# The aim of a threshold search: 9.5 entries over the kept count in place of 8.5

## The chip, the cores and the metric

The kernel runs on one core of a Trainium2 chip. The metric is the device time of one execution in microseconds (us), as the median of several runs. TensorE (PE; its weight loads are PEld), VectorE (DVE), ScalarE (ACT), GpSimd (POOL) and the DMA queues work side by side and are held together by semaphores.

## The reference

The input is 2048 tokens of 1024 numbers, drawn once from a fixed seed. After a layer norm come an attention with 32 query heads of width 32 over 8 key heads, and a feed-forward part with a small router; both are added to the input. What matters here is the mask of the attention. Of the causal scores of a query only the largest survive:

```python
num_remain = max(min(Sq, MIN_REMAIN), Sq - int(Sq * MASK_OUT))   # 205 for Sq = 2048
_, draft_indices = jax.lax.top_k(draft, num_remain)
mask = mask.at[b_idx, h_idx, s_idx, draft_indices].set(0.0)
...
attn = jax.nn.softmax(scores, axis=-1)
```

So each of the 32 x 2048 rows of scores needs the value of its 205th largest entry. The kernel calls this number KEEP.

## The kernel before

Five programs run one after the other: the tokens (layer norm, V, the router's inputs), the router, the heads (K, Q, rotation, and the mean and spread of every row of scores, from moments), the attention, and the output. The attention is the longest. It loops over 8 groups (one key head and its 4 query heads each), and in a group over 16 tiles of 128 queries in the order 0, 3, 5, 7, 9, 11, 13, 15, 14, 12, 10, 8, 6, 4, 2, 1. Tile b has 128(b+1) keys. The loop over groups is a hardware loop, the 16 tiles are unrolled, and four stages of neighbouring tiles overlap.

A row of scores is turned into gaps, the row's maximum minus the score, so the entries to keep are the 205 smallest gaps. For 15 of the 16 tiles (all but tile 0, which has under 205 keys) their limit is searched, for 128 queries and 4 heads at a time:

1. A first threshold comes from the row's mean and spread and a normal tail that is to hold AIM entries; AIM is KEEP + 8.5 (L48, and L1473 for the table of tails).
2. ScalarE counts the gaps under the threshold (`probe`, L1030), and VectorE moves it by the missing number of entries times the expected spacing (`better_guess`, L1144).
3. A second count, and a second move by a secant step, which is left out where the count lies within 4 of AIM (NEAR, L1161).
4. A third count. GpSimd marks the entries under the threshold (`pick_near`), VectorE takes the 8 largest of them from each of 11 parts of the row (`candidates`), and sorts the largest 24 (WINDOW) out of these (`rounds`).
5. If the third count is j over 205, with j from 0 to 23, the j-th of the sorted entries is the limit (`settle`, L1198). A row is marked bad where j lies outside, or where one part holds 8 entries over the limit, so that a ninth may have been lost:

```python
V.tensor_scalar(small[:, 2], small[:, 0], -(WINDOW - 1) / 2, None, ALU.add)
...
step(V.tensor_tensor(small[:, 3], small[:, 1], c, ALU.is_gt))
last = V.scalar_tensor_tensor(bad[:], small[:, 5], (WINDOW / 2) ** 2, small[:, 3], ALU.is_gt, ALU.max)
```

6. `check_flag` (L1223) brings the marks to VectorE's sequencer. For each of the 4 heads with a bad row among its 128 queries it runs `bisect` (L1237), a loop of 31 turns that finds the limit bit by bit for all 128 queries of that head:

```python
with dve.If(found > 0):
    for r in range(R):
        one = dve.value_load(flag[0:1, r:r + 1])
        with dve.If(one > 0):
            bisect(s, r)
```

7. `keep` (L1262) applies the limits to the gaps, from where the transposes and the product with V go on.

So the kernel's time depends on the data at one place: how many times `bisect` runs. All of this is in VectorE's program order; `keep` of the tile stands behind `check_flag`, and the next tile's reading of scores behind `keep`.

Of the kernel before, what the change touches and what calls it, by code (L numbers as in the profile page):

```python
# [38 lines left out]
KEEP = max(min(S, 128), S - int(S * 0.9))  # L39
# [5 lines left out]

ROUNDS = 3
WINDOW = 8 * ROUNDS
AIM = KEEP + 8.5  # L48
NEAR = 4.0
PARTS = 11  # L50
CHUNK = 1024
# [628 lines left out]
def attention_program(nc, qk_d, vt_d, stat_d, at_d, wf, bb, xt_d, zp_d, y_d, ident, ident_bf, causal_bf, bits, ranks, floors, head_rows_d):  # L680
# [7 lines left out]
    with ExitStack() as ctx:  # L688
# [425 lines left out]
        def _(dve):  # L1114
            V = nc.vector
            dve.wait_ge(consts_in, PRIMED + 16 * 7)
            with dve.Fori(0, G) as g:
# [3 lines left out]
                def step(instruction):  # L1121
                    put(instruction)
                    sync()
# [20 lines left out]
                def better_guess(s, n):  # L1144
# [3 lines left out]
                    first, off = miss[:, 0], miss[:, n - 1]  # L1148
                    step(V.tensor_scalar(off, sums[:, s % 2, n - 1], -0.5, AIM - plan.keys[s] / 2, ALU.mult, ALU.add))
                    step(V.tensor_tensor(upd[:, 1], off, guess[:, 1, plan.tile[s]], ALU.mult))  # L1150
# [287 lines left out]
def normal_tail(share):  # L1438

    low, high = -10.0, 10.0  # L1440
    for _ in range(60):
        z = (low + high) / 2
        if math.erfc(z / math.sqrt(2)) / 2 > share:
            low = z
        else:
            high = z
    return z
# [8 lines left out]
def constants():  # L1456
# [12 lines left out]
    for n in range(1, S + 1):  # L1469
        if n < KEEP + WINDOW:  # L1470
            zrow[1, n - 1] = -BIG
        else:
            z = normal_tail(AIM / n)  # L1473
            zrow[0, n - 1] = z
# [50 lines left out]
```

## Time and profile before

| | us |
|---|---|
| median of 3 runs | 5817.07 |
| lowest and highest run | 5805.12, 5820.57 |
| the profiled execution | 5824.95 |
| its span, first to last instruction | 5823.2 |
| VectorE busy in it | 3880.8 |
| TensorE busy | 3902.4 |
| ScalarE busy | 3159.7 |
| GpSimd busy | 1684.9 |

No engine is busy for more than 67% of the span: the attention is a chain that hops between engines, tile after tile. Busy time is summed over the whole program and says little on a single stage; the rows further down are read by group and by tile.

### The profile page before, as it was taken

How to read it: one execution, taken by the hardware profiler on the slowest of the kernel's cores; microseconds unless marked ns; L12 is line 12 of the kernel's file. 1: busy time of each engine (PE TensorE's matmuls, PEld its weight loads, DVE VectorE, ACT ScalarE, POOL GpSimd, SP SyncE). 2: the span in 40 equal slices, each digit the busy share in tenths (PEclk: the TensorE clock that was granted, in tenths of full speed). 3: DMA queues.
4: the chain of work that ended last, by engine and by line, in shares of the span. 5: the costliest groups of instructions: out<-in, count | busy, mean ns of one | idle time of the engine just before them, and what ended most of it. 6: DMA issues, size and time to landing. Idle time of an engine off the chain costs nothing. (4 is left out here: it accounts for less than half of the span.)

```text
span 5823.2 us, 88724 instructions
## 1 busy us (share of the span) xinstructions
PE 3902.4 (67%) x22724; PEld 2210.2 (38%) x22724; DVE 3880.8 (67%) x16089; ACT 3159.7 (54%) x5196; POOL 1684.9 (29%) x1119
## 2 busy tenths in 40 slices
PE   6488887776537754775547667767764477577679
PEld 5344443334324432343224433433442234334434
DVE  2222223888678867886778768868886788688831
ACT  1011112787448744885448657856873487478710
POOL 0000001453224322442224234424431244244300
PEclk8788887667556765676656756765675567666789
DMA  2301011001100010001000110010001000100034
GB/s 93 123 37 44 37 44 49 21 17 33 33 11 17 24 42 15 16 21 44 18 11 17 32 35 21 21 43 21 21 21 42 16 16 21 47 21 16 25 127 137
DMA packets 135205, 210.95 MB, mean 36 GB/s; under 512 B 30265, under 2 KB 97349, under 8 KB 130117
## 3 DMA queue, kind: packets, MB, share of 16 engines
q1 hardware_dynamic: 85510, 154.09, 8.0%
q10 hardware_dynamic: 49120, 50.71, 2.5%
q8 instruction: 175, 2.87, 0.2%
q14 instruction: 400, 3.28, 0.2%
HBM read 151.53 MB, written 53.22 MB: 35 GB/s over the span
## 5 line engine op out<-in xcount | busy, mean ns | idle before, releaser
L882 POOL TENSOR_TENSOR near<-side,gap 128x512 f32<-128x512 fp8e4 (+14 forms) x480 | 1070.6, 2247 | 2236.0 <-DVE gap L1265 1500.8
L1044 ACT ACTIVATE junk<-gap,thr 128x512 fp8e4<-128x512 f32 (+14 forms) x960 | 1204.9, 1255 | 313.9 <-DVE thr L1164 272.4
L912 PE MATMUL at_ps_s<-at_kt,at_qt 32*128 32x512 f32 (+3 forms) x2560 | 979.1, 899 | 416.2 <-DVE gap L1132 374.6
L944 PE MATMUL at_ps_o<-pt,v_sb 128*32 128x128 f32 x8704 | 533.2, 323 | 677.2 <-ACT pt L1028 674.1
L1179 DVE MAX8 cand<-near 128x8 f32<-128x128 f32 (+20 forms) x5280 | 931.7, 252 | 79.5 <-POOL near L882 69.7
L1132 DVE TENSOR_SCALAR_CACHE_REDUCE gap<-at_ps_s 128x1024 f32<-128x1024 f32 (+7 forms) x768 | 670.5, 910 | 342.9 <-PE at_ps_s L919 184.1
L1028 ACT ACTIVATE pt<-at_ps_t 128x512 f32<-128x512 f32 x1088 | 629.0, 593 | 374.6 <-PE at_ps_t L932 374.0
L932 PE MATMUL at_ps_t<-at_id_sb,gap 128*128 128x128 f32 x4352 | 776.8, 317 | 0.0
L1044 ACT ACTIVATE side<-gap,thr 128x512 fp8e4<-128x512 f32 (+14 forms) x480 | 601.1, 1252 | 311.2 <-DVE thr L1169 289.9
L1056 ACT ACTIVATE exps<-gap 128x512 f32<-128x512 f32 (+14 forms) x480 | 529.7, 1150 | 382.1 <-DVE gap L1265 380.8
L1265 DVE SCALAR_TENSOR_TENSOR gap<-gap,cut,exps 128x512 f32<-128x512 f32 (+14 forms) x480 | 653.1, 1415 | 107.7 <-DVE flag L1228 76.0
L868 POOL TENSOR_SCALAR gap<-gap,row_max 128x1792 f32<-128x1792 f32 (+15 forms) x512 | 594.1, 1177 | 212.7 <-DVE row_max L1141 212.7
L912 PEld LDWEIGHTS at_ps_s<-at_kt,at_qt 32*128 32x128 f32 x2560 | 336.4, 290 | 820.4 <-DVE gap L1132 538.7
L932 PEld LDWEIGHTS at_ps_t<-at_id_sb,gap 128*128 128x128 f32 x4352 | 545.4, 159 | 228.6 <-issue 215.4
L985 PE MATMUL at_ps_x<-f_weights,f_xt 128*128 128x128 f32 x2048 | 471.9, 424 | 192.4 <-ACT share L1074 192.4
L944 PEld LDWEIGHTS at_ps_o<-pt,v_sb 128*32 128x32 f32 x8704 | 184.7, 117 | 951.5 <-ACT pt L1028 904.5
L985 PEld LDWEIGHTS at_ps_x<-f_weights,f_xt 128*128 128x128 f32 x2048 | 445.2, 329 | 207.3 <-issue 207.3
L1190 DVE MAX8 best<-cand 128x8 f32<-128x88 f32 x1440 | 254.3, 239 | 26.3 <-DVE cand L1179 9.8
L969 PE MATMUL at_ps_x<-at_id_sb,rden 128*4 128x128 f32 x128 | 46.5, 364 | 304.6 <-DVE rden L1276 303.3
L1395 PE MATMUL o_ps<-wo_sb,o_at 128*128 128x512 f32 x512 | 223.0, 599 | 19.8 <-DMA wo_sb<-wo 19.8
L532 PE MATMUL ps_p<-h_xt,w_sb 128*128 128x512 f32 x512 | 225.7, 594 | 0.0
L1194 DVE MATCH_REPLACE8 cand<-best,cand 128x88 f32<-128x88 f32 x960 | 214.1, 234 | 0.0
(167 smaller groups left out, 3632.5 us busy)
## 6 DMA issues: line engine op xcount, KB each, us to landing
f_xt<-xt_d SPq DMA_DIRECT2D x128, 512.0 KB
qk_d<-qk SPq DMA_DIRECT2D x16, 1024.0 KB, 3.9
xin<-x SPq DMA_DIRECT2D x16, 512.0 KB, 4.0
xt_d<-xt ACTq DMA_DIRECT2D x16, 512.0 KB, 2.7
h_xt<-xt_d ACTq DMA_DIRECT2D x4, 2048.0 KB, 14.2
w_sb<-wqk SPq DMA_DIRECT2D x8, 1024.0 KB, 6.7
at_kt<-qk_d SPq DMA_DIRECT2D x8, 1024.0 KB, 6.7
at_qt<-qk_d SPq DMA_DIRECT2D x128, 64.0 KB, 2.8
```

The costliest lines, as they stand in the source:

```text
L868: nc.gpsimd.tensor_scalar(gap_of(s, r, n), gap_of(s, r, n), -1.0, row_max[:, s % 2, r:r + 1], ALU.mult, ALU.add).then_inc(gap_ready, 1)
L882: nc.gpsimd.tensor_tensor(near[:, r % 2, 0:n], side[:, r, 0:n], gap_of(s, r, n), ALU.mult).then_inc(near_ready, 1)
L912: mm = pe.matmul(ps_s[:, ch % 2, k:k + w], qt[rows, s % 4], kt[rows, k0 + k:k0 + k + w], start=True, stop=not diagonal, skip_group_check=True)
L932: mm = pe.transpose(ps_t[:, b % 2, bass.ts(r, P)], gap_of(s, r, plan.keys[s])[:, bass.ts(j, P)], id_sb[:])
L944: mm = pe.matmul(ps_o[HD * r:HD * (r + 1), 0:P], v_sb[:, j], pt[:, b % 2, bass.ts(r, P)], start=(j == 0), stop=(j == plan.tile[s]), skip_g ...
L985: pe.matmul(into, f_xt[:, t % 2, c], f_weights[:, c], start=(c == 0), stop=False, skip_group_check=True)
L1028: nc.scalar.activation(pt[:, b % 2], ps_t[:, b % 2], ACT.Copy).then_inc(pt_ready, 1)
L1044: nc.scalar.activation(signs, gap_of(s, r, N), ACT.Sign, bias=thr[:, s % 3, r:r + 1], scale=-ODD, accum_out=sums[:, s % 2, n, r:r + 1], sa ...
L1056: nc.scalar.activation(exp_of(s, r, N), gap_of(s, r, N), ACT.Exp, scale=-1.0).then_inc(exp_ready, 1)
L1132: V.tensor_scalar(gap_of(s, r, plan.keys[s])[:, k0:k0 + n], ps_s[:, ch % 2, 0:n], SCALE, None, ALU.mult, ALU.max, accum_out=part_max[:, r, ...
L1179: last = V.max(cand[:, r, p], near[:, r % 2, p * N // PARTS:(p + 1) * N // PARTS])
L1265: V.scalar_tensor_tensor(gap_of(s, r, N), gap_of(s, r, N), cut[:, s % 2, r:r + 1], exp_of(s, r, N), ALU.is_le, ALU.mult, accum_out=den[:, ...
```

## The change

One constant is another. It enters the kernel as an immediate of L1149 and through the table `zrow` of the first guesses (L1473), which the host makes. No instruction is added, removed or moved.

```diff
 ROUNDS = 3
 WINDOW = 8 * ROUNDS
-AIM = KEEP + 8.5
+AIM = KEEP + 9.5
 NEAR = 4.0
 PARTS = 11
```

The places where it is used:

```python
step(V.tensor_scalar(off, sums[:, s % 2, n - 1], -0.5, AIM - plan.keys[s] / 2, ALU.mult, ALU.add))
...
z = normal_tail(AIM / n)
```

## Rows read from the trace of the kernel before

**Rows 1.** The page's head: span, and busy us (share) xinstructions of each engine.
```profile
span 5823.2 us, 88724 instructions
PE 3902.4 (67%) x22724; PEld 2210.2 (38%) x22724; DVE 3880.8 (67%) x16089; ACT 3159.7 (54%) x5196; POOL 1684.9 (29%) x1119
```
**Rows 2.** Instructions of L1243: count, ns min/median/max, first and last start.
```profile
L1243 DVE MEMSET f_bits<- x4: 59/59/59, 1585.2 to 4485.5; 128x1 int32 x4
```
**Rows 3.** Instructions on the tile f_try, same columns, shapes last.
```profile
L1248 DVE TENSOR_TENSOR f_try<-f_bits,bits_sb x124: 158/160/161, 1585.7 to 4555.3; 128x1 int32<-128x1 int32 x124
L1249 DVE TENSOR_SCALAR_CACHE_REDUCE near<-gap,f_try x124: 745/879/1547, 1585.9 to 4555.5; 128x512 f32<-128x512 f32 x62, 128x768 f32<-128x768 f32 x31, 128x1280 f32<-128x1280 f32 x31
```
**Rows 4.** Instructions of L1219, which runs once in each group, same columns.
```profile
L1219 DVE TENSOR_SCALAR cut<-cut,floor_sb x8: 229/229/231, 1486.7 to 5565.7; 128x4 f32<-128x4 f32 x8
```
**Rows 5.** Windows from L1219 to L1219, groups 1 to 7: length, busy (x), PEclk, DMA.
```profile
1486.74:2101.15 614.41, 365.42 (x2382) 209.58 (x2382) 473.35 (x2035) 378.94 (x613) 210.55 (x139) 0.64 0.08 24
2101.15:2705.30 604.15, 366.69 (x2382) 209.21 (x2382) 465.08 (x2035) 378.89 (x613) 210.50 (x139) 0.65 0.08 24
2705.30:3336.77 631.47, 365.67 (x2382) 209.90 (x2382) 489.93 (x2036) 378.86 (x613) 210.53 (x139) 0.64 0.07 23
3336.77:3876.07 539.30, 365.38 (x2382) 209.80 (x2382) 421.95 (x1847) 378.78 (x613) 210.51 (x139) 0.66 0.09 27
3876.07:4415.38 539.31, 371.92 (x2382) 212.51 (x2382) 422.03 (x1847) 378.78 (x613) 210.48 (x139) 0.65 0.09 27
4415.38:5026.38 611.00, 366.51 (x2382) 209.01 (x2382) 465.05 (x2036) 378.95 (x613) 210.54 (x139) 0.64 0.08 24
5026.38:5565.66 539.28, 367.61 (x2382) 210.66 (x2382) 421.90 (x1847) 378.80 (x613) 210.47 (x139) 0.66 0.08 24
```
**Rows 6.** Timeline of DVE, group 2: start, us, engine, line, operation [idle before].
```profile
2168.36 0.14 DVE L1228 TENSOR_REDUCE flag<-flag 1x1 int32<-1x4 int32 x1
2169.54 0.06 DVE L1243 MEMSET f_bits<- 128x1 int32 x1 [1.04 <-issue]
2169.97 0.16 DVE L1248 TENSOR_TENSOR f_try<-f_bits,bits_sb 128x1 int32<-128x1 int32 x1 [0.38 <-DVE f_bits L1243]
2170.17 0.74 DVE L1249 TENSOR_SCALAR_CACHE_REDUCE near<-gap,f_try 128x512 f32<-128x512 f32 x1
...
2172.07 0.16 DVE L1248 TENSOR_TENSOR f_try<-f_bits,bits_sb 128x1 int32<-128x1 int32 x1 [0.57 <-DVE f_bits L1254]
...
2234.18 0.15 DVE L1258 COPY cut<-f_bits 128x1 f32<-128x1 f32 x1 [0.29 <-DVE f_bits L1254]
2236.69 0.75 DVE L1265 SCALAR_TENSOR_TENSOR gap<-gap,cut,exps 128x512 f32<-128x512 f32 x1 [2.35 <-remote]
```
**Rows 7.** Timeline of DVE, group 6, second turn of the loop.
```profile
4488.63 0.16 DVE L1248 TENSOR_TENSOR f_try<-f_bits,bits_sb 128x1 int32<-128x1 int32 x1 [0.83 <-DVE f_bits L1254]
```
**Rows 8.** Timelines of ACT, PE and POOL: first instruction after group 2's loop.
```profile
2237.48 0.63 ACT L1056 ACTIVATE exps<-gap 128x512 f32<-128x512 f32 x1 [65.71 <-DVE gap L1265]
...
2239.73 0.37 PE L969 MATMUL at_ps_x<-at_id_sb,rden 128*4 128x128 f32 x1 [67.25 <-DVE rden L1276]
...
2239.74 1.56 POOL L882 TENSOR_TENSOR near<-side,gap 128x768 f32<-128x768 fp8e4 x1 [77.97 <-DVE gap L1265]
```
**Rows 9.** Windows from the flag's end (L1228) to keep (L1265), the four loops.
```profile
1583.66:1660.09 76.43, 3.14 (x16) 0.91 (x12) 51.45 (x189) 1.84 (x3) 0.00 (x0) 0.50 0.00 0
2168.50:2236.69 68.19, 3.22 (x16) 0.91 (x12) 43.20 (x190) 1.62 (x3) 0.00 (x0) 0.50 0.00 0
2873.98:2966.58 92.60, 2.69 (x18) 1.62 (x16) 67.98 (x189) 2.15 (x3) 0.00 (x0) 0.50 0.00 0
4483.35:4558.25 74.90, 3.20 (x16) 0.92 (x12) 43.19 (x188) 1.62 (x3) 0.00 (x0) 0.50 0.00 0
```
**Rows 10.** Timeline of DVE, group 4, a stage without a loop.
```profile
3433.51 0.14 DVE L1228 TENSOR_REDUCE flag<-flag 1x1 int32<-1x4 int32 x1
3434.67 1.02 DVE L1265 SCALAR_TENSOR_TENSOR gap<-gap,cut,exps 128x768 f32<-128x768 f32 x1 [1.01 <-issue]
```

## The prediction

> **What bounds the kernel now.** The page's head comes first: TensorE and VectorE are each busy for 67% of the span, ScalarE for 54% [rows 1], so no engine bounds the whole. Since the change only alters numbers, the next question is what in the time hangs on numbers. That is `bisect`, and its first instruction, L1243, ran 4 times, from 1585.2 to 4485.5 us [rows 2]. Each run has 31 turns, 124 in all: 62 on rows of 512 keys, 31 on 768, 31 on 1280 [rows 3], which is two runs on tile 3 and one each on tiles 5 and 9.
>
> What a run costs is read from the groups. L1219 runs once per group, at its last searched tile, so from one to the next is the length of a group [rows 4, 5]. Three groups (4, 5 and 7, counted from 0) last 539.30, 539.31 and 539.28 us with 1847 VectorE instructions. The other four, with some 189 more, last 614.41 (group 1), 604.15 (group 2), 631.47 (group 3) and 611.00 (group 6). Busy time of ScalarE and GpSimd is the same in all seven within 0.2 us [rows 5]. So a run of the loop lengthens its group by nearly all of itself.
>
> Why it isn't hidden: `keep` stands behind it on VectorE, and the rest behind `keep`. In group 2 ScalarE waits 65.71 us for `keep`, TensorE 67.25 for the inverse behind it, GpSimd 77.97 [rows 8]. The reader is to see that in the four stretches from the flag to `keep` the other engines do 2 to 5 us of work and then nothing, and that PE's granted clock is at its lower level, 1.2 GHz [rows 9]. After a loop nothing has been worked off ahead but those few us.
>
> **The change part by part.** The instruction streams are identical, so queues, DMAs and waits are the same; only the number of runs of `bisect` can differ, and with it the time.
>
> *How many go.* The inputs are fixed, and the search is arithmetic on them. I followed the steps of lines L1149 to L1169 and L1206 to L1215 for all 58,240 rows of 229 keys and more, in float32, on the reference's inputs, outside the chip. With 8.5 four rows are marked bad, one each in group 1 tile 5, group 2 tile 3, group 3 tile 9 and group 6 tile 3. Those are the groups with the longer windows [rows 5], and with their 768, 512, 1280 and 512 keys the widths of the loops [rows 3]: two runs have 512, and VectorE's busy time of 43.2 us stands in groups 2 and 6 [rows 9]. The trace thus bears out the arithmetic at 8.5, in place and width. All four miss in the same way: a third count of 204, one too few, so that j is -1. No row is over 23, none fails by the parts. The three counts of these rows:
>
> - query 681 (group 1): 186, 220, 204 with 8.5; 187, 222, 204 with 9.5
> - query 411 (group 2): 232, 220, 204; 233, 220, 210
> - query 1273 (group 3): 190, 224, 204; 190, 225, 208
> - query 463 (group 6): 226, 219, 204; 227, 220, 206
>
> With 9.5 the last three are inside the window, and no other row falls out: the lowest of the others has j = 0 (3 rows), the highest j = 20. The one of group 1 stays bad. Its count of 222 asks for a secant step between 187 and 222 to 214.5, and as the row's entries are unevenly spaced there, the step again lands at 204. So 3 of 4 runs go, those of groups 2, 3 and 6.
>
> *What each gives back.* Against the 539.30 of an undisturbed group [rows 5]:
>
> - group 2, 512 keys: 604.15 - 539.30 = 64.85 us
> - group 3, 1280 keys: 631.47 - 539.30 = 92.17 us
> - group 6, 512 keys: 611.00 - 539.30 = 71.70 us
> - sum 228.7 us. The run of group 1, 614.41 - 539.30 = 75.1 us, stays.
>
> The second reading is the loop's own stretch. From the flag to `keep` it is 68.19, 92.60 and 74.90 us [rows 9]. A stage that skips the loop has 3434.67 - (3433.51 + 0.14) = 1.02 us there [rows 10]. The differences are 67.17, 91.58 and 73.88, in sum 232.6 us. I take 228.7, since it is measured where the time ends, from group to group; the 3.9 us between I put down to what the other engines did ahead in the loop's first us. That fits the inside of a loop: from 2169.97 to 2234.18 it is 64.21 us for 31 turns, 2.07 us each, and the first turn takes 2172.07 - 2169.97 = 2.10 [rows 6].
>
> That the two loops of 512 keys differ by 7 us is no error of reading: the wait at the head of a turn is 0.57 us in group 2 and 0.83 in group 6 [rows 6, 7], and 31 x 0.26 = 8.1 us. Both loops go, so whatever makes the difference doesn't matter to the sum.
>
> A rule to weigh. In rows 9 PE's granted clock is 0.50 while it idles, and in whole groups 0.64 to 0.65 with a loop and 0.65 to 0.66 without [rows 5]; if PE came out of each loop slower than it would otherwise be, the group would grow by more than the loop's stretch, but over the three it grows by 3.9 us less. The Trainium skill, "TensorE: Matmul & The Clock Gate" (section "HAM oscillation — how this bites in real kernels"), says that TensorE that has sat idle starts its next work throttled. By it the sum would be over 232.6 us; by the rows it is 228.7, and the page's loss, if it is there, is smaller than what was worked ahead.
>
> **The sum.** The profiled execution took 5824.95 us, of which 5823.2 are its span; 5824.95 - 228.7 = 5596.2. It lay 7.9 us over the median of the three runs; 5817.07 - 228.7 = 5588.4. The forecast is for a median, so I say 5590, 3.9% less than before.
>
> **The rivals.**
>
> *All four runs go.* Had the whole distribution of third counts moved up by one entry, every 204 would have become 205. For it: all four misses are by a single entry. Against it: the second step is a secant between two counts, no shift, and followed through it gives 204 again for query 681. Then 228.7 + 75.1 = 303.8 us go: 5824.95 - 303.8 = 5521 us.
>
> *Fewer go, or none.* The chip's counts may differ from the arithmetic by a rounding. The nearest is query 463, with 206 (j = 1), then 1273 with 208. If 463 stays, 5596.2 + 71.7 = 5668; if none is rescued, 5825, no change. Against it: random errors of the size 1e-5 on the scores, and 1e-4 of the spread either way, leave the sets of bad rows as they are, at 8.5 and at 9.5.
>
> *Other rows fall out at the far end: the side that is slower.* A higher aim puts more entries over the limit, and a part of the row that holds 8 of them over the limit marks it bad. The rule of the parts is the mechanism, settle's L1213 to L1215 the place. Its price grows with the keys: from 768 to 1280 it is (92.17 - 75.11) / 512 = 0.033 us a key, so 92.2 + 768 x 0.033 = 118 us for 2048 keys. One such row would make 5596 + 118 = 5714, still faster. Two (236 us) eat the gain, 5832; from three on, 5950, it is slower by 2%. For it: at 9.5 one row (group 6, tile 5) has a part whose 8th entry is the limit itself, one entry from being bad. Against it: none is bad in the arithmetic, and no loop in the trace came from this rule.
>
> *The time isn't on the path.* If other engines filled the loop's time, nothing would be gained: 5825. The windows of rows 5 speak against it, 539.3 against 604 to 631.
>
> **How the numbers follow.** Three runs gone: 0.92. All four gone: 0.02. One or two gone: 0.02. One further row by the parts, with three gone: 0.01. No net change (none gone, or two wide rows new, or the time hidden): 0.02. Slower by three wide rows: 0.01. What a measurement of this kernel can tell from no change is about 0.3%, 17 us; the first four cases are all faster by over that, 0.97 together, no change is 0.02, slower 0.01.
>
> The range is that of the likeliest case, since the others hold 0.08. Its ends: the lowest run before with the larger sum, 5805.12 - 232.6 = 5572.5, and the profiled execution with the smaller, 5596.2. The three runs before differ by 15.45 us, and as three are few, I add half of that, 7.7, at both ends: 5565 to 5604.
>
> **What would show it.** In the changed kernel's trace L1243 stands once, near 1585 us, with 31 turns on 768 keys. The windows of L1219 are 539.3 us long but for the first, 614.4, and from its first to its last start it is 4079.0 [rows 4] - 228.7 = 3850.3 us. PE, ScalarE and GpSimd have the same busy time; VectorE loses 43.2 + 68.0 + 43.2 = 154 us of busy time [rows 9] and some 566 instructions, 188 or 189 a loop [rows 5]. L1243 at another group or width than these four would show that the counts moved otherwise; L1243 standing once with a span cut by much less than 228 us would show that the loop was hidden after all.

## The result and the profile after

The changed kernel takes 5575.19 us in the median of 4 runs (5573.7 to 5580.84), the kernel before 5814.91 (5805.12 to 5820.57): a ratio of 0.9591, with a 95% interval of 0.9575 to 0.9608. That is 239.7 us less. The forecast was 5590, the range 5565 to 5604.

The page's head of the changed kernel, and its row for ScalarE's exponentials (busy, mean ns, idle before them and what ended it):

```profile
span 5571.9 us, 87656 instructions
PE 3885.3 (70%) x22724; PEld 2202.1 (40%) x22724; DVE 3724.7 (67%) x15525; ACT 3158.9 (57%) x5196; POOL 1685.1 (30%) x1119
L1056 ACT ACTIVATE exps<-gap 128x512 f32<-128x512 f32 (+14 forms) x480 | 529.7, 1150 | 152.4 <-DVE gap L1265 151.1
```

The same row of the page before:

```profile
L1056 ACT ACTIVATE exps<-gap 128x512 f32<-128x512 f32 (+14 forms) x480 | 529.7, 1150 | 382.1 <-DVE gap L1265 380.8
```

PE, ScalarE and GpSimd have the instructions of [rows 1]. VectorE has 564 fewer and 156 us less to do. ScalarE's wait for `keep` (L1265) has shrunk from 380.8 to 151.1 us, by 229.7: that is the loops' time as another engine sees it. TensorE's busy time has shrunk too, by 17.1 us with the same instructions; the cause of that comes to light further down.

The instructions of L1243 and of the tile f_try in the changed kernel, with the columns of [rows 2, 3], and those of L1219 as in [rows 4]:

```profile
L1243 DVE MEMSET f_bits<- x1: 59/59/59, 1569.4 to 1569.4; 128x1 int32 x1
```
```profile
L1248 DVE TENSOR_TENSOR f_try<-f_bits,bits_sb x31: 158/159/160, 1569.8 to 1640.1; 128x1 int32<-128x1 int32 x31
L1249 DVE TENSOR_SCALAR_CACHE_REDUCE near<-gap,f_try x31: 1011/1012/1014, 1570.0 to 1640.3; 128x768 f32<-128x768 f32 x31
```
```profile
L1219 DVE TENSOR_SCALAR cut<-cut,floor_sb x8: 229/230/230, 1470.8 to 5314.2; 128x4 f32<-128x4 f32 x8
```

One run of `bisect` is left, on 768 keys. The windows from L1219 to L1219, as in [rows 5]:

```profile
1470.79:2085.19 614.40, 365.33 (x2382) 209.61 (x2382) 473.17 (x2036) 378.92 (x613) 210.52 (x139) 0.64 0.07 24
2085.19:2624.49 539.30, 364.63 (x2382) 209.20 (x2382) 421.89 (x1847) 378.84 (x613) 210.58 (x139) 0.66 0.08 27
2624.49:3163.78 539.29, 367.36 (x2382) 210.61 (x2382) 421.86 (x1847) 378.80 (x613) 210.61 (x139) 0.66 0.08 27
3163.78:3699.69 535.91, 367.79 (x2382) 208.88 (x2382) 421.61 (x1847) 378.62 (x613) 210.51 (x139) 0.67 0.09 27
3699.69:4238.98 539.29, 365.88 (x2382) 210.08 (x2382) 421.81 (x1847) 378.79 (x613) 210.54 (x139) 0.66 0.08 27
4238.98:4778.29 539.31, 367.94 (x2382) 210.55 (x2382) 421.71 (x1848) 378.76 (x613) 210.52 (x139) 0.66 0.09 27
4778.29:5314.18 535.89, 367.83 (x2382) 208.94 (x2382) 421.60 (x1847) 378.57 (x613) 210.48 (x139) 0.67 0.08 24
```

Groups 2, 3 and 6 have come down to 539.30, 539.29 and 539.31 us. They gave back 64.85, 92.18 and 71.69, in sum 228.7. The span fell by 5823.2 - 5571.9 = 251.3, so 22.6 us have another source. Two places hold them: groups 4 and 7 are 3.4 us shorter each (6.8), and the first L1219 comes 1486.7 - 1470.8 = 15.9 us earlier. Behind the last L1219 both have the same 257.5 to 257.7 us. What these 22.6 us are is the first question of the experiments.

### The profile page after: what moved, and what is told of

It reads as the page before. It is cut to its first block and busy times, and to the rows that moved or that the text cites. A ratio compares the mean times of both kernels' runs of the same rounds, so it can differ in the third digit from the quotient of the medians.

```text
span 5571.9 us, 87656 instructions
## 1 busy us (share of the span) xinstructions
PE 3885.3 (70%) x22724; PEld 2202.1 (40%) x22724; DVE 3724.7 (67%) x15525; ACT 3158.9 (57%) x5196; POOL 1685.1 (30%) x1119
## 5 line engine op out<-in xcount | busy, mean ns | idle before, releaser
L1265 DVE SCALAR_TENSOR_TENSOR gap<-gap,cut,exps 128x512 f32<-128x512 f32 (+14 forms) x480 | 653.3, 1414 | 106.4 <-DVE flag L1228 83.7
L1056 ACT ACTIVATE exps<-gap 128x512 f32<-128x512 f32 (+14 forms) x480 | 529.7, 1150 | 152.4 <-DVE gap L1265 151.1
```

Source lines behind the costliest of these rows:

```text
L1056: nc.scalar.activation(exp_of(s, r, N), gap_of(s, r, N), ACT.Exp, scale=-1.0).then_inc(exp_ready, 1)
L1265: V.scalar_tensor_tensor(gap_of(s, r, N), gap_of(s, r, N), cut[:, s % 2, r:r + 1], exp_of(s, r, N), ALU.is_le, ALU.mult, accum_out=den[:, ...
```

## The experiments

The theory (A): only the runs of `bisect` cost time, which of them happen follows from arithmetic on the inputs, and the 22.6 us are scatter from one execution to the next. The rivals: the aim saves time outside the loops (B), a good part of a loop is hidden (C), the chip's counts follow the arithmetic only roughly, or a higher aim is always better.

### The branch never taken, at the old aim

```diff
-                    with dve.If(found > 0):
+                    with dve.If(found > 1000):
```

This leaves out the bisection of the four bad heads. The code stays where it was.

> Aim 8.5 as before, but the branch to bisect asks for over 1000 bad rows, so it is never taken; the limits of the four bad heads are left as settle put them. Theory A (only the loops' runs cost time): the four runs go, 228.7 + 75.1 = 303.8 us, and from 5815 us it comes to 5511; the groups' windows are all 539.3 us or, as two of the changed kernel were, 535.9. Theory B (the new aim also saves time outside the loops, the 11 us by which the median fell below the sum): the 8.5 keeps those 11 us, and this kernel takes some 11 us more than the one with aim 10.0 in this job. Theory C (a good part of a loop's time is hidden by work done ahead): clearly less than 300 us go, over 5520.

Measured: 5507.97 us (5495.07 to 5511.8, 4 runs), against 5815.58 for the kernel before in the same job; ratio 0.9475 (0.9459 to 0.9491). That is 307.6 us less, where A said 303.8. Its windows of groups 1, 2, 3 and 6:

```profile
1460.66:1999.97 539.31, 366.25 (x2382) 210.32 (x2382) 421.78 (x1847) 378.76 (x613) 210.49 (x139) 0.66 0.09 27
1999.97:2539.26 539.29, 365.47 (x2382) 209.86 (x2382) 421.86 (x1847) 378.78 (x613) 210.50 (x139) 0.66 0.09 27
2539.26:3078.57 539.31, 367.59 (x2382) 210.74 (x2382) 421.82 (x1847) 378.78 (x613) 210.49 (x139) 0.66 0.09 27
...
4157.19:4696.48 539.29, 365.52 (x2382) 209.94 (x2382) 421.64 (x1847) 378.78 (x613) 210.47 (x139) 0.66 0.09 27
```

With the aim of before and no loop, all four are undisturbed groups of 539.3 us, the one of group 1 too. Nothing of the loops was hidden but what the windows already leave out: C falls.

### The aim at 10.0

```diff
-AIM = KEEP + 8.5
+AIM = KEEP + 10.0
```

> Aim 10.0. By the arithmetic on the inputs no row is bad, query 681 included, so L1243 never runs. Theory A: the same time as the kernel whose branch is never taken, within 0.3%, 5500 to 5511 us (5575.2 - 75.1 = 5500 from the changed kernel, 5511 from before). Theory B: some 11 us or more below that kernel. Rival on the counts (the chip's counts follow the arithmetic only roughly): one or more loops appear, each with 65 to 118 us.

Measured: 5507.52 us (5497.58 to 5511.74, 4 runs), ratio 0.9468 (0.945 to 0.9485). No instruction of L1243 is in its trace; query 681 has been rescued. It takes what the branch never taken takes, 5507.97, though that kernel's aim is 8.5. So the aim does nothing to the time outside the loops, as far as medians of four runs tell that spread over 14 to 17 us; that is against B. This version is faster than both kernels, by 5575.19 - 5507.52 = 67.7 us than the changed one (A had 75.1). The 7.4 us between are about two groups of 535.9 us, as the changed kernel's profile has them; whether its other runs had such groups no trace shows.

### The kernel before, once more

No edit.

> The kernel before, profiled once more. Theory A (the fall beyond the sum, 251.3 us of span against 228.7, is scatter of the stage ahead of the attention and of the TensorE clock): the groups' windows are again 614.4, 604.1, 631.5, 611.0 and 539.3 (or 535.9), and the first start of L1219 lies anywhere from 1460 to 1487 us. Theory B (the aim shortens the time outside the loops): it lies near 1487 again.

Measured: 5817.77 us (one run). Its windows of groups 1 to 3 and 6, and its L1219:

```profile
1479.51:2093.92 614.41, 367.43 (x2382) 210.56 (x2382) 473.21 (x2036) 378.76 (x613) 210.32 (x139) 0.64 0.08 24
2093.92:2698.07 604.15, 366.26 (x2382) 209.37 (x2382) 464.89 (x2035) 378.91 (x613) 210.35 (x139) 0.65 0.08 24
2698.07:3329.54 631.47, 365.28 (x2382) 209.72 (x2382) 489.84 (x2036) 378.63 (x613) 210.30 (x139) 0.64 0.07 23
...
4408.14:5019.13 610.99, 366.79 (x2382) 209.15 (x2382) 464.85 (x2035) 378.77 (x613) 210.34 (x139) 0.65 0.08 24
```
```profile
L1219 DVE TENSOR_SCALAR cut<-cut,floor_sb x8: 228/229/229, 1479.5 to 5558.4; 128x4 f32<-128x4 f32 x8
```

The groups repeat to 0.02 us. The first L1219 does not: it starts at 1479.5 where it was 1486.7 [rows 4], with the same program. In the branch never taken, which also has aim 8.5, it starts at 1460.7, earlier than in the changed kernel (1470.8), and at aim 10.0 at 1474.3:

```profile
L1219 DVE TENSOR_SCALAR cut<-cut,floor_sb x8: 229/229/230, 1460.7 to 5235.8; 128x4 f32<-128x4 f32 x8
```
```profile
L1219 DVE TENSOR_SCALAR cut<-cut,floor_sb x8: 228/229/230, 1474.3 to 5249.5; 128x4 f32<-128x4 f32 x8
```

With the aim of 8.5 it lies anywhere from 1460.7 to 1486.7, so the 15.9 us are scatter. Most of it arises in the heads program. Its stretch, from the first start of L515 to the last end of L653, before, in the branch never taken, and after (columns as in [rows 5]):

```profile
298.27:949.78 651.51, 588.52 (x2176) 300.12 (x2176) 188.14 (x308) 97.84 (x222) 0.00 (x0) 0.85 0.09 36
```
```profile
295.30:923.39 628.09, 564.48 (x2176) 292.12 (x2176) 187.93 (x308) 97.88 (x222) 0.00 (x0) 0.89 0.09 38
```
```profile
295.50:934.08 638.58, 575.18 (x2176) 296.30 (x2176) 187.94 (x308) 97.88 (x222) 0.00 (x0) 0.87 0.09 37
```

The instructions are the same, and the program took 651.5, 628.1 and 638.6 us. TensorE's granted clock was 0.85 in the execution that was profiled before, 0.89 with the branch never taken and 0.87 after, and its matmuls took the more time the lower it was. Of the 15.9 us, 12.9 lie here and 2.8 ahead of it.

### The aim in the middle of the window, 11.5

```diff
-AIM = KEEP + 8.5
+AIM = KEEP + 11.5
```

> Aim 11.5, the middle of the 24 sorted entries. By the arithmetic no row is short any more, but two are bad by the rule of the parts: group 1 tile 15 (2048 keys) and group 7 tile 7 (1024 keys). Theory A: L1243 runs twice, there, at 118 and 75.1 + 256 x 0.033 = 83.6 us by the slope from 768 to 1280 keys, together 202 us over the kernel with aim 10.0: 5702 to 5713 us, slower than the changed kernel. Rival (only the distance to the window's lower end counts, so a higher aim is always better): no loop, 5500 to 5511.

Measured: 5714.39 us (5698.71 to 5715.89, 4 runs), ratio 0.9819 (0.9799 to 0.9839): 207 us over aim 10.0, and slower than the changed kernel. Its loops, and its windows of groups 1 and 7:

```profile
L1249 DVE TENSOR_SCALAR_CACHE_REDUCE near<-gap,f_try x62: 1277/1812/2348, 1782.2 to 5046.9; 128x2048 f32<-128x2048 f32 x31, 128x1024 f32<-128x1024 f32 x31
```
```profile
1479.95:2135.36 655.41, 367.23 (x2382) 210.21 (x2382) 514.53 (x2035) 378.77 (x613) 210.50 (x139) 0.63 0.07 22
...
4831.86:5456.49 624.63, 365.34 (x2382) 209.41 (x2382) 481.43 (x2036) 378.87 (x613) 210.49 (x139) 0.64 0.07 21
```

Two loops run, in groups 1 and 7, on 2048 and 1024 keys, as the arithmetic has it. Over 539.3 they cost 116.1 and 85.3 us; expected were 118 and 83.6. The whole lies 1.4 us over the 5702 to 5713 that A had. The place of the rows is the arithmetic's; that the rule of the parts marked them follows from it, and the trace itself doesn't say which of the two conditions did. So a higher aim is not always better.

### The new aim in the moves alone

```diff
-AIM = KEEP + 8.5
+AIM = KEEP + 9.5
...
-            z = normal_tail(AIM / n)
+            z = normal_tail((KEEP + 8.5) / n)
```

> The aim is 9.5 in the two moves of the threshold (L1149), while the table of the first guesses (L1473) stays at 8.5. By the arithmetic on the inputs two loops run, group 1 tile 5 (768 keys) and group 3 tile 9 (1280 keys): queries 411 and 463 are rescued by the moves, query 1273 is not. Theory A: 75.1 + 92.2 = 167.3 us over no loop, 5667 to 5678 us. Rival (the moves alone do it, since they follow the guess and correct it): one loop, the changed kernel's 5575 us. Rival (the guess does it): four loops, 5815.

Measured: 5668.05 us (5661.69 and 5674.41), ratio 0.9748 (0.9726 to 0.977). Two loops run:

```profile
L1249 DVE TENSOR_SCALAR_CACHE_REDUCE near<-gap,f_try x62: 1010/1280/1547, 1562.8 to 2873.7; 128x768 f32<-128x768 f32 x31, 128x1280 f32<-128x1280 f32 x31
```

The two loops of 512 keys are gone by the moves alone; the one of 1280 keys in group 3 needs the table too.

### The new aim in the table alone

```diff
-            z = normal_tail(AIM / n)
+            z = normal_tail((KEEP + 9.5) / n)
```

> The table of first guesses is made for 9.5, the two moves keep 8.5. By the arithmetic on the inputs five loops run: the four of before and group 2 tile 12 (1664 keys). Theory A: 303.8 us and 105 us for 1664 keys (by 0.033 us a key from 92.2 at 1280), over 5508: 5917 us, slower than before. Rival (the guess and the moves each rescue a part): three loops or fewer, under 5755 us.

Measured: 5913.28 us (one run), 100 us over the 5813.24 of the kernel before beside it. Five loops, and the window of group 2 with two of them:

```profile
L1249 DVE TENSOR_SCALAR_CACHE_REDUCE near<-gap,f_try x155: 745/1012/1947, 1572.1 to 4646.1; 128x512 f32<-128x512 f32 x62, 128x768 f32<-128x768 f32 x31, 128x1664 f32<-128x1664 f32 x31, 128x1280 f32<-128x1280 f32 x31
```
```profile
2086.95:2796.82 709.87, 368.34 (x2382) 210.39 (x2382) 545.10 (x2223) 378.87 (x613) 210.32 (x139) 0.62 0.07 20
```

The new loop of 1664 keys costs 709.87 - 604.15 = 105.7 us (expected 105). Half of the change rescues two runs of four, the other half none and adds one; together they rescue three. Such steps can't be added up, they have to be followed row by row.

### The heads in reverse

```diff
-                        for r in range(R):
+                        for r in reversed(range(R)):
                             one = dve.value_load(flag[0:1, r:r + 1])
```

> Aim 8.5; check_flag goes through the four heads in the order 3, 2, 1, 0, so that the copy of bisect that runs in group 2 (head 0) stands last in its stage's code, in place of first, and that of group 6 (head 2) second in place of third. Same four loops. Theory A (the 7 us between the two loops of 512 keys come from where the copy lies in the code, by way of the jump back at each turn): the wait at the head of a turn changes in at least one of the two, from 0.55 to 0.77 us or back, and with it that group's length by 31 x 0.22 = 7 us, from 604.1 or from 611.0. Rival (they come from the time or the group): 604.1 and 611.0 again, to 0.3 us. In both the whole stays within 15 us of the kernel before.

Measured: 5801.9 us (one run). Its windows of groups 2 and 6, and the second turn of the loop in group 6:

```profile
2084.93:2689.08 604.15, 365.89 (x2382) 209.15 (x2382) 464.96 (x2035) 379.00 (x613) 210.54 (x139) 0.65 0.08 24
...
4399.15:5003.31 604.16, 367.62 (x2382) 209.98 (x2382) 464.93 (x2035) 379.11 (x613) 210.48 (x139) 0.65 0.08 24
```
```profile
4469.90 0.16 DVE L1248 TENSOR_TENSOR f_try<-f_bits,bits_sb 128x1 int32<-128x1 int32 x1 [0.56 <-DVE f_bits L1254]
```

Group 6 has lost its 6.8 us (610.99 to 604.16) with the same loop on the same data, and the wait at the head of its second turn has gone from 0.83 [rows 7] to 0.56. A later turn of that loop, before and here:

```profile
4555.29 0.16 DVE L1248 TENSOR_TENSOR f_try<-f_bits,bits_sb 128x1 int32<-128x1 int32 x1 [0.77 <-DVE f_bits L1254]
```
```profile
4471.98 0.16 DVE L1248 TENSOR_TENSOR f_try<-f_bits,bits_sb 128x1 int32<-128x1 int32 x1 [0.55 <-DVE f_bits L1254]
```

The 31 x 0.22 = 6.8 us are the group's; the prediction's 8.1 came from the second turns alone. Group 2 is as it was, though its copy moved from first to last. So it is the order of the copies, and with it the place of the loop's code, that made the difference, and not the time or the group.

### Both kernels, profiled again

No edit. What was left was the two groups of 535.9 us. Such short groups had by then come in three traces (the changed kernel, the moves alone, the table alone), which all have a 9.5 somewhere, and in none without one.

> The changed kernel, profiled once more. Theory A (the two groups of 535.9 us are scatter of the TensorE clock): the short groups are at other places than 4 and 7, or there are none; the others are 539.3 and group 1 is 614.4. Theory B (something of the new aim shortens just these groups): groups 4 and 7 are 535.9 us again.

> The changed kernel, profiled a third time. Theory A and B as for the second: short groups of 535.9 us at other places than 4 and 7 or none (A), or at 4 and 7 again (B).

> The kernel before, profiled a third time. Theory A: a short group of 535.9 us may turn up here too among groups 4, 5 and 7, and the other lengths are those of the first two profiles. Theory B: groups 4, 5 and 7 are all 539.3 us, as in both profiles of before so far.

Measured: 5595.46 and 5580.66 us for the changed kernel, 5815.84 for the one before. Groups 4 and 7 of the changed kernel, second and third profile:

```profile
3178.88:3718.20 539.32, 367.23 (x2382) 210.35 (x2382) 421.90 (x1848) 378.73 (x613) 210.35 (x139) 0.66 0.09 27
...
4796.79:5336.10 539.31, 365.17 (x2382) 209.49 (x2382) 421.85 (x1847) 378.63 (x613) 210.34 (x139) 0.66 0.08 24
```
```profile
3164.16:3703.45 539.29, 366.04 (x2382) 209.98 (x2382) 421.77 (x1847) 378.79 (x613) 210.47 (x139) 0.66 0.09 27
...
4782.06:5321.35 539.29, 365.96 (x2382) 210.17 (x2382) 421.86 (x1847) 378.79 (x613) 210.48 (x139) 0.66 0.08 24
```

The same program has no short group in either, so they don't come with the aim each time. The third profile of the kernel before has none either, which both theories allow. In all, short groups came in three of the five traces with a 9.5 and in none of the seven without: whether the aim makes them more likely isn't shown, and at 3.4 us each they are all that is left of B. L1219 in the second profile of the changed kernel:

```profile
L1219 DVE TENSOR_SCALAR cut<-cut,floor_sb x8: 229/230/230, 1485.9 to 5336.1; 128x4 f32<-128x4 f32 x8
```

From the first to the last it is 5336.1 - 1485.9 = 3850.2 us, where the forecast was 3850.3. This execution of the changed kernel also has its first L1219 within 1 us of the profile before [rows 4], and takes 5595.46 us, against the 5596.2 that the sum gave on that profile.

## Why the prediction was right, and where it was off

- *Three of four runs go, that of group 1 stays.* Right: L1243 stands once, with 31 turns on 768 keys. The arithmetic held in four further settings: at aims 10.0 and 11.5, in the moves alone and in the table alone, the loops came in the groups and at the widths that it gave.
- *What each gives back.* Right to 0.02 us for each: 64.85, 92.18 and 71.69 against 64.85, 92.17 and 71.70. The reading from group to group was the right one of the two; the loop's own stretch, with 232.6 us, is 3.9 too much. The 3.9 us are not one effect, though: in groups 2 and 6 (512 keys) the group grows by 2.3 and 2.2 us less than the stretch, in group 3 (1280 keys) by 0.6 us more. Part of that is the 1.02 us of [rows 10], taken for all three: in the changed kernel the same stage of group 3 waits 2793.90 - (2793.07 + 0.15) = 0.68 us from the flag to `keep`. From `keep` to the end of the group, group 2 needs 468.61 us with the loop and 470.59 without, group 3 370.19 and 369.88 (the starts of `keep` are in the rows below). So a gain behind the loop shows in group 2 and not in group 3. That it is work done ahead, as the prediction has it, remains an argument; no run tested it.
- *The rule on the clock.* Windows of ten us from `keep` on, groups 2 and 3, before and after (columns as in [rows 5], the granted clock third from the end):

```profile
2236.69:2246.69 10.00, 4.76 (x15) 2.30 (x17) 9.14 (x40) 8.57 (x16) 5.15 (x4) 0.50 0.00 1
2246.69:2256.69 10.00, 7.54 (x29) 4.86 (x28) 7.45 (x38) 3.72 (x8) 3.77 (x4) 0.51 0.02 7
2966.58:2976.58 10.00, 3.18 (x17) 1.73 (x19) 9.39 (x18) 8.12 (x10) 3.74 (x2) 0.50 0.00 2
2976.58:2986.58 10.00, 7.95 (x26) 2.46 (x24) 7.31 (x25) 9.76 (x12) 7.36 (x3) 0.50 0.04 13
```
```profile
2153.90:2163.90 10.00, 6.17 (x27) 2.96 (x27) 9.16 (x40) 7.85 (x16) 4.63 (x3) 0.50 0.00 2
2163.90:2173.90 10.00, 7.54 (x33) 4.56 (x32) 6.80 (x35) 4.92 (x9) 3.53 (x4) 0.58 0.03 7
2793.90:2803.90 10.00, 5.25 (x32) 2.95 (x32) 9.40 (x18) 9.60 (x13) 3.75 (x2) 0.50 0.01 3
2803.90:2813.90 10.00, 7.95 (x26) 2.45 (x24) 7.31 (x25) 9.76 (x12) 7.35 (x3) 0.50 0.04 13
```

  Behind a loop TensorE works at 0.50, its lower level of 1.2 GHz, but in the changed kernel the same stage starts at 0.50 without a loop too. Of these windows only the second ten us of group 2 are lower with it, 0.51 against 0.58, and in the second profile of the changed kernel they have 0.53. So a loop had little clock to take away, and a net loss isn't seen in the sum of the groups. The Trainium skill, "TensorE: Matmul & The Clock Gate" (section "HAM oscillation — how this bites in real kernels"), expects work behind an idle stretch to start throttled; the 0.50 behind both loops agrees, but it is there without them too.
- *The sum.* Off by 14.8 us in the median, 0.27%, and by 22.6 us from one profile to the other. The step that failed is the base: the profiled execution before and the median of the runs were taken as where the rest of the program stays. The rest scatters. Of the 22.6 us, 15.9 lie ahead of the first L1219, 12.9 of them in the heads program, and 6.8 in two groups of 535.9. Neither comes with the change each time: the second profile of the changed kernel has neither, and gives the sum to 0.7 us. Such short groups turned up in the first profile of the changed kernel (4 and 7), in the moves alone (4) and in the table alone (7), with a granted clock of 0.67 instead of 0.66; what makes a group short stays open. That the range held the median hangs on its allowances, not on the mechanism: the lowest run before less 228.7 is 5576.4, and the median lies 1.2 us under that. Either of the two allowances takes it in, the larger sum of 232.6 (5572.5) or the added 7.7 us (5568.7). Between single executions, 5573.7 to 5595.46 us, the scatter is larger than the 15.45 us that the three runs of before had shown.
- *What would show it.* L1243, the windows but for the two short groups, and VectorE's busy time (156 us less, forecast 154; 564 instructions, forecast 566) came as forecast. TensorE's busy time, forecast as the same, fell by 17.1 us, 13.3 of them in the heads program at its higher granted clock (588.52 to 575.18): the same scatter.
- *All four go.* Not at 9.5; it needs aim 10.0, and then gives 5507.5.
- *Other rows fall out at the far end.* Not at 9.5. As a mechanism with a price it was sized well (118 us forecast for 2048 keys, 116.1 measured), and at 11.5, by the arithmetic, it decides.
- *The time isn't on the path.* It is: with the branch never taken all four loops' time is gone, from group to group.

## What to carry to other kernels

Where a kernel has a slow path behind a data-dependent branch, count how many times it ran in the trace, and price it by comparing a stretch that had it with a like one that hadn't; here that price was good to 0.02 us. If the inputs are fixed, which rows take the slow path is arithmetic: follow it row by row, check it against the places where the trace shows the path taken, and don't reason from averages, since an aim of 9.5, 10.0 and 11.5 left 1, 0 and 2 runs. An aim that is tuned to these inputs has its best value for them alone.

## What the runs showed of the hardware

- The price of a turn of a loop depends on where its code lies: the same turn waits 0.55 us at its head in group 2, and in group 6 0.77 to 0.83 before and 0.55 with the heads reversed, 6.8 us over 31 turns. At aim 11.5 the loop of group 7, another copy, has a third value, 0.64:

```profile
5043.99 0.16 DVE L1248 TENSOR_TENSOR f_try<-f_bits,bits_sb 128x1 int32<-128x1 int32 x1 [0.64 <-DVE f_bits L1254]
```

  The Trainium skill, "Runtime: NRT & Kernel Launch" (section "Instruction fetch mechanics"), says that a taken jump out of the instructions at hand makes the engine fetch the target first. That would fit a dependence on place; no run here shows the fetch.
- The heads program took 23.4 us more in one execution than in another with the same instructions (651.5 and 628.1 us), with the granted clock at 0.85 and 0.89 in the two, while a group of the attention repeats to 0.1 us as long as it isn't one of the short ones.
